# DVE takes a batch's logits one beat later, and the first expert's output weight is loaded behind its rows

## The chip, the cores and the metric

The kernel runs on one core of one Trainium2 chip. The metric is the device time of one execution in microseconds. The engines named below are TensorE (PE, matmuls), VectorE (DVE), ScalarE (ACT), GpSimd (POOL, which here issues the indirect DMAs), and SyncE (SP, which issues the plain DMAs). They run side by side and order themselves by semaphores.

## The reference

The input x is 16 sequences of 256 tokens of 256 numbers; ctx_1024 has the same shape. Three residual steps follow each other, each on the layer norm of what stands before it:

```python
x = x + _L0_attn_ref(_layernorm(x, axis=-1), ...)         # a selective state-space scan
x = x + _L0_xattn_ref(ctx_1024, _layernorm(x, axis=-1))   # dynamic time warping
x = x + _L0_ffn_ref(_layernorm(x, axis=-1), gate_kernel, w0, w1, wo)
```

The second step aligns each context sequence with its sequence by dynamic time warping and adds, for each token, the sum of the context rows that the path puts on it. The third is a mixture of 64 experts, of which each token uses two:

```python
gate_logits = jnp.einsum('te,ex->tx', x, gate_kernel)
weights, selected = jax.lax.top_k(gate_logits, TOP_K)
weights = jax.nn.softmax(weights.astype(jnp.float32), axis=-1)
...
inter = jax.nn.silu(h0) * h1          # h0, h1: the token's row by its expert's w0 and w1
out_sorted = jax.lax.ragged_dot(inter, wo, group_sizes)
```

Each expert has w0 and w1 of 256 x 512 and wo of 512 x 256, that is three arrays of 512 KB. There are 4096 tokens, so 8192 pairs of a token and an expert.

## The kernel before, in words

The stages run one after the other: the scan (`states`), the warping's cost table (`wave`), the way back through it (`trace_back`), then `expand`, `experts` and `combine`. The change touches `expand` and the first loads of `experts`.

`expand` works on one batch (256 tokens, two tiles of 128) at a time, in a software pipeline of beats. Each engine has its own instruction stream, written out by hand, in which beat b does different steps of different batches:

- PE (L1741 on): `rank(b-3)`, `logits(b-2)`, `expanded(b+1)`, `turn(b-1)`. `expanded` sums the context rows that belong to each token and adds x. `turn` transposes the normalized rows. `logits` multiplies them by the gate. `rank` counts, for every token and expert, how many tokens ahead of it chose that expert.
- ACT: `normalize(b-1)`, `far(b+2)`, `roots(b)`, `added(b+1)` (it takes the expanded sums out of PSUM), `take_turned(b-1)`.
- DVE: the masks for `expanded` of the next batch; mean and variance (`statistics`, `aggregate`) and the inverse root (`nearness`, `invert`, four small `newton` steps) of batch b; `largest` and `where` (the two largest logits of each token and their experts), `mark` and `choose` (the choice as zeros and ones) of batch b-2; two sums over the chosen, `sum_up(., 0)` and `sum_up(., 1)`, one per tile; and `pick`, `position`, `address` of batch b-3, which turn the ranks into the slots that the tokens take in a table in memory.
- POOL (`enter`, L1400): per batch, once `address` has made its slots, four indirect DMAs that scatter the tokens' numbers into the table `bucket` (L1406).
- SP: per batch, the normalized rows to memory (L1391).

Where these meet: `largest(b)` waits for `logits(b)` (L1533), `statistics(b)` waits for ACT's `added(b)`, which waits for PE's `expanded(b)`; `enter(b)` waits for `address(b)`; `rank(b)` waits for `sum_up(b, 0)`.

Behind the last batch, PE and DVE work out in turns which expert comes when (`ORDER`), POOL reads the table's filled part back (L1443) once all scatters have landed, and DVE makes the list of the rows that each expert wants (`TABLE`, L1683). POOL then gathers the first expert's rows (L1450), SP has loaded the first expert's three weights since `ORDER` (L1394). Then a barrier of all engines ends the stage.

`experts` runs over 63 experts, fullest first, wide and narrow in turns. SP waits for the first expert's rows and loads the weights of the next three (L1870, four buffers in a ring). PE transposes the rows, waits until all three weights of the expert are there (`K.w_in[r]`, L1992), and does `up` (w0, w1) and `down` (wo). The semaphore counts 16 per weight, 48 per expert, so the first `up` waits for wo too.

Of the kernel before, what the change touches and what calls it, by code (L numbers as in the profile page):

```python
# [15 lines left out]
B, L, D = 16, 256, 256  # L16
# [134 lines left out]
def expert_at(K, eng, k):  # L151
    return eng.value_load(K.order[0:1, TURN[k]:TURN[k] + 1], min_val=0, max_val=E - 1)
# [1135 lines left out]
def expand(K):  # L1288
# [6 lines left out]
    with ExitStack() as c:  # L1295
# [88 lines left out]
        real = lambda b: 0 <= b < B  # L1384
        beats = range(-2, B + 1)

        @block.sync
        def _(sp):
            for b in range(B):
                sp.wait_ge(xn_ok, b + 1)  # L1390
                sp.dma_start(K.xn_dram[b * L:(b + 1) * L, :].rearrange("(t p) d -> p t d", p=P),  # L1391
                             xn[b % 4][:, :, :]).then_inc(xn_out[b % 4], 16)
            sp.wait_ge(row_ok, ORDER)
            load_weights(K, sp, expert_at(K, sp, 0), 0)  # L1394
            for u in range(4):
                sp.wait_ge(xn_out[u], 16 * (B // 4))

# [57 lines left out]
        def _(dve):  # L1455
# [74 lines left out]
            def largest(b):  # L1530
                dve.wait_ge(l_mm, b + 1)
                for t in range(2):
                    at_most[b] = did(nc.vector.max(most[:, 2 * b + t, :], l_ps[b % 2][:, t, 0:E]))  # L1533
# [44 lines left out]
                                               op1=ALU.add).then_inc(slot_ok, 1)  # L1578

            masks(0)  # L1580
            for b in range(B + 3):
                if real(b + 1):
                    masks(b + 1)
                if real(b - 3):
                    sum_up(b - 3, 1)
                if real(b):
                    statistics(b)
                if real(b - 2):
                    largest(b - 2)
                if real(b):  # L1590
                    aggregate(b)
                if real(b - 2):
                    where(b - 2)
                if real(b):
                    nearness(b)
                if real(b - 3):
                    pick(b - 3)
                if real(b):
                    invert(b)
                if real(b - 2):  # L1600
                    mark(b - 2)
                if real(b):
                    newton(b, 0)
                if real(b - 3):
                    position(b - 3)
                if real(b):
                    newton(b, 1)
                if real(b - 2):
                    choose(b - 2)
                if real(b):  # L1610
                    newton(b, 2)
                if real(b - 3):
                    address(b - 3)
                if real(b):
                    newton(b, 3)
                if real(b - 2):
                    sum_up(b - 2, 0)

            dve.wait_ge(constant, ALL)
            nc.vector.tensor_tensor(gap[:, :], most[:, :, 1], most[:, :, 0], ALU.subtract).then_inc(top, 1)  # L1620
# [121 lines left out]
        def _(pe):  # L1742
# [39 lines left out]
                nc.tensor.matmul(to, earlier[:, :], chosen[:, ts, :], start=False, stop=True).then_inc(rank_mm, 1)  # L1782

            expanded(0)
            for b in range(B + 3):
                if real(b - 3):
                    rank(b - 3)
                if real(b - 2):
                    logits(b - 2)
                if real(b + 1):  # L1790
                    expanded(b + 1)
                if real(b - 1):
                    turn(b - 1)
# [25 lines left out]
            m.then_inc(row_mm, 1)  # L1819


def load_weights(K, sp, e, r):

    one = lambda w: w[bass.ds(e, 1), :, :].rearrange("a (c p) f -> p (a c) f", p=P)
    for w, dram in zip(K.w[r], (K.w0_dram, K.w1_dram, K.wo_dram)):
        sp.dma_start(w[:, :, :], one(dram)).then_inc(K.w_in[r], 16)


def experts(K):
# [3 lines left out]
    with ExitStack() as c:  # L1833
# [34 lines left out]
        @block.sync  # L1868
        def _(sp):
            sp.wait_ge(x_in[0], moved(0))  # L1870
            for k in range(1, WRING):
                load_weights(K, sp, expert_at(K, sp, k), k)
            for k in range(WRING, RANKS):
# [360 lines left out]
```

## Time and profile before

| | us |
|---|---|
| three runs | 1426.33, 1431.63, 1432.83 (median 1431.63) |
| the profiled execution | 1430.96 |
| its span, first to last instruction | 1429.1 |
| routing stage (`expand`) | about 771 to 915 |
| experts | about 915 to 1385 |
| combine | about 1385 to 1429 |

Busy shares of the whole span are 70% for PE, 63% for DVE, 46% for POOL and 39% for ACT, but they are averages over stages of different kinds. The times in the rows below count from the span's start.

### The profile page before, as it was taken

The numbers are of one execution on the slowest core, as the hardware profiler recorded it, in microseconds if no ns is written. First come the engines' busy times: TensorE is split into PE (matmuls) and PEld (weight loads), VectorE is DVE, ScalarE is ACT, GpSimd is POOL, SyncE is SP. The second block draws the span as 40 slices with busy tenths as digits, with TensorE's granted clock in tenths as the row PEclk, the third lists the DMA queues.
The fourth block names the chain that finished last, engine by engine and source line by source line (L and its number), as shares of the span: only waits on it lengthen the run. The fifth ranks groups of instructions, "written<-read, shape, count | busy, mean of one in ns | idle before, by whom it ended". The sixth has DMA issues, their size and how long they took to land. (4 is left out here: it accounts for less than half of the span.)

```text
span 1429.1 us, 20200 instructions
## 1 busy us (share of the span) xinstructions
PE 998.8 (70%) x6497; PEld 906.6 (63%) x6497; DVE 899.2 (63%) x2056; ACT 563.0 (39%) x1252; POOL 662.7 (46%) x605
## 2 busy tenths in 40 slices
PE   3667878777787762777003775499999998989950
PEld 1556767667677652666002664499989888888840
DVE  1999999999999950888887564133323232323217
ACT  3667787776877651443001552021111111111110
POOL 5886887878778721000100456344443434434310
PEclk9799999999999995555556996599999999999985
DMA  6544546555465511113030111588877878877629
GB/s 200 179 142 141 170 141 179 158 159 183 137 185 165 166 41 38 30 31 55 36 118 8 45 38 31 162 302 273 260 262 255 272 257 270 261 259 256 216 73 342
DMA packets 171160, 231.98 MB, mean 162 GB/s; under 512 B 42172, under 2 KB 95788, under 8 KB 170352
## 3 DMA queue, kind: packets, MB, share of 16 engines
q1 hardware_dynamic: 152924, 207.06, 46.7%
q0 software_dynamic: 11280, 19.06, 4.0%
q10 hardware_dynamic: 6852, 4.57, 1.0%
q8 instruction: 52, 0.85, 0.2%
q14 instruction: 52, 0.43, 0.1%
HBM read 202.78 MB, written 23.65 MB: 158 GB/s over the span
## 5 line engine op out<-in xcount | busy, mean ns | idle before, releaser
L856 PE MATMUL st_y_ps<-ident,st_hc 128*128 128x128 f32 x2048 | 278.7, 295 | 112.7 <-DVE st_hc L499 112.7
L856 PEld LDWEIGHTS st_y_ps<-ident,st_hc 128*128 128x128 f32 x2048 | 261.2, 207 | 134.3 <-DVE st_hc L499 133.4
L381 POOL TENSOR_TENSOR st_u<-st_dx,codes 128x1024 f32<-128x1024 f32 x128 | 299.0, 2362 | 37.5 <-DVE st_h L491 36.9
L491 DVE TENSOR_TENSOR_SCAN st_h<-st_da,st_u 128x512 f32<-128x512 f32 x256 | 297.6, 1203 | 9.6 <-POOL st_u L381 9.6
L1960 PE MATMUL mo_h<-mo_xt,w 128*128 128x128 f32 (+17 forms) x2048 | 283.8, 290 | 1.9 <-DVE mo_xt L2057 1.9
L1960 PEld LDWEIGHTS mo_h<-mo_xt,w 128*128 128x128 f32 x2048 | 273.5, 194 | 6.4 <-issue 2.5
L2063 DVE TENSOR_TENSOR mo_inter<-mo_silu,mo_h 128x128 f32<-128x128 f32 (+17 forms) x256 | 74.6, 303 | 289.0 <-ACT mo_silu L2034 231.0
L1901 POOL DMA_INDIRECT outs<-mo_o,choice x95 | 93.6, 985 | 243.8 <-DVE mo_o L2074 229.4
L622 ACT ACTIVATE st_da<-st_delta,st_a_neg 128x510 f32<-128x510 f32 x256 | 171.6, 685 | 66.9 <-DVE st_h L491 60.1
L2034 ACT ACTIVATE mo_silu<-mo_h 128x128 f32<-128x128 f32 (+17 forms) x256 | 70.6, 290 | 319.6 <-PE mo_h L1960 227.6
L499 DVE TENSOR_TENSOR st_hc<-st_h,st_cps 128x1024 f32<-128x1024 f32 x128 | 152.6, 1192 | 0.0
L1091 PE MATMUL wv_e<-wv_r,wv_shift 128*128 128x1 f32 x274 | 75.8, 347 | 54.2 <-DVE wv_r L1029 54.0
L1091 PEld LDWEIGHTS wv_e<-wv_r,wv_shift 128*128 128x128 f32 x274 | 68.5, 312 | 61.9 <-issue 60.4
L1974 PE MATMUL mo_ot_ps<-mo_inter,wo 128*128 128x190 f32 (+16 forms) x512 | 89.9, 310 | 25.1 <-DVE mo_inter L2063 21.4
L1894 POOL DMA_INDIRECT mo_xg<-xn,table x93 | 90.3, 971 | 34.5 <-issue 28.1
L1974 PEld LDWEIGHTS mo_ot_ps<-mo_inter,wo 128*128 128x128 f32 x512 | 74.7, 193 | 32.5 <-DVE mo_inter L2063 27.7
L629 ACT ACTIVATE st_cps<-codes 128x512 f32<-128x512 f32 x128 | 76.7, 599 | 40.1 <-DVE st_hc L499 39.8
L1406 POOL DMA_INDIRECT bucket<-ex_row,ex_slot x64 | 62.7, 979 | 62.1 <-DVE ex_slot L1576 44.7
L1966 PE MATMUL mo_o_ps<-wo,mo_inter 128*128 128x256 f32 x256 | 73.9, 392 | 0.0
L1081 ACT ACTIVATE wv_r<-wv_e,wv_edge_big 128x1 f32<-128x1 f32 x137 | 35.8, 261 | 64.6 <-PE wv_e L1091 64.6
L1693 ACT ACTIVATE ex_apart<-ex_col,ex_mid 128x256 f32<-128x256 f32 x32 | 14.2, 496 | 94.9 <-DVE ex_mid L1471 94.9
L1158 POOL MEMSET tb_shift<- 128x128 f32 x1 | 0.2, 206 | 110.6 <-POOLq L918 110.6
(301 smaller groups left out, 1348.5 us busy)
## 6 DMA issues: line engine op xcount, KB each, us to landing
codes<-bc SPq DMA_DIRECT2D x256, 256.0 KB, 3.9
w<-in_L_ffn_w_dram SPq DMA_DIRECT2D x128, 512.0 KB
wo<-in_L_ffn_wo_dram SPq DMA_DIRECT2D x64, 512.0 KB
co_got<-outs SPq DMA_DIRECT2D x16, 512.0 KB, 6.0
x<-in_x_dram SPq DMA_DIRECT2D x8, 512.0 KB, 9.4
st_cx<-in_ctx_dram SPq DMA_DIRECT2D x8, 512.0 KB, 4.4
dist<-st_dd SPq DMA_DIRECT2D x8, 512.0 KB, 4.8
codes<-wv_code SPq DMA_DIRECT2D x32, 128.0 KB, 3.4
```

The lines of the kernel that those rows point to most:

```text
L381: nc.gpsimd.tensor_tensor(u_sb[k % URING][:, :, :], dx[p % 2][:, :, :], over_chunks(b_sb[k % BRING]), ALU.mult).then_inc(u_ok, 1)
L491: nc.vector.tensor_tensor_scan(h_sb[k % HRING][:, dh, :], da_ps[dh][:, :], u_sb[k % URING][:, dh, :], 0.0, ALU.mult, ALU.add).then_inc(h_o ...
L499: nc.vector.tensor_tensor(hc_sb[k % RING][:, :, :], h_sb[k % HRING][:, :, :], over_chunks(c_ps[k % 2][:, :]), ALU.mult).then_inc(hc_ok, 1)
L622: nc.scalar.activation(by_batch(da_ps[dh][:, :]), by_batch(delta[p % 2][:, dh, :]), ACT.Exp, scale=a_neg[:, dh, n:n + 1]).then_inc(da_ok, 1)
L629: nc.scalar.activation(c_ps[k % 2][:, :], c_sb[k % CRING], ACT.Copy).then_inc(c_ok, 1)
L856: m = nc.tensor.matmul(y_ps[t // 2][:, t % 2, dh * P:(dh + 1) * P], hc_sb[k % RING][:, dh, t * P:(t + 1) * P], K.ident[:, :], start=False, ...
L1091: nc.tensor.matmul(e_ps[t % 4][:, 0:1], K.shift[:, :], r[:, t + 1, SW:SW + 1], start=True, stop=True).then_inc(e_mm, 1)
L1894: nc.gpsimd.indirect_dma_start(xg[k % XR][0:n, a, :], None, K.xn_dram[:, :], bass.IndirectOffsetOnAxis(ap=K.table[0:n, at:at + 1], axis=0) ...
L1901: nc.gpsimd.indirect_dma_start(K.outs_dram[:, :], bass.IndirectOffsetOnAxis(ap=K.choice[0:n, at:at + 1], axis=0), o_sb[k % XR][0:n, a, :], ...
L1960: ins = nc.tensor.matmul(h_ps[m][:, i, 0:n], K.w[r][i][:, c_, m * P:(m + 1) * P], xt[u][:, c_, 0:n], start=(c_ == 0), stop=(c_ == DC - 1))
L1974: ins = nc.tensor.matmul(ot_ps[:, c_, 0:n], K.w[r][2][:, m, c_ * P:(c_ + 1) * P], inter[m][:, 0:n], start=(m == 0 and c_ == 0), stop=(m == ...
L2063: nc.vector.tensor_tensor(inter[m][:, 0:n], silu[m][:, 0:n], h_ps[m][:, 1, 0:n], ALU.mult).then_inc(inter_ok, 1)
```

## The change

In DVE's stream the steps of a batch that follow from its logits move one beat back: `largest`, `where`, `mark`, `choose` and the first sum are of batch b-3 instead of b-2, the second sum, `pick`, `position` and `address` of batch b-4 instead of b-3. They also no longer alternate with the steps of the normalization, but stand in groups. The loop has one beat more. In PE's stream `rank` is of batch b-4 instead of b-3. ACT, POOL and the plain steps of SP keep their order in this stage.

The first expert's wo is no longer loaded behind `ORDER` with w0 and w1, but as the first load of `experts`, behind the wait for the expert's rows.

```diff
             sp.wait_ge(row_ok, ORDER)
-            load_weights(K, sp, expert_at(K, sp, 0), 0)
+            load_weights(K, sp, expert_at(K, sp, 0), 0, slice(0, 2))
...
-            for b in range(B + 3):
+            for b in range(B + 4):
                 if real(b + 1):
                     masks(b + 1)
+                if real(b - 4):
+                    sum_up(b - 4, 1)
                 if real(b - 3):
-                    sum_up(b - 3, 1)
+                    largest(b - 3)
+                    where(b - 3)
+                    mark(b - 3)
+                    choose(b - 3)
+                    sum_up(b - 3, 0)
                 if real(b):
                     statistics(b)
...
                     aggregate(b)
...
                     nearness(b)
-                if real(b - 3):
-                    pick(b - 3)
+                if real(b - 4):
+                    pick(b - 4)
+                    position(b - 4)
                 if real(b):
                     invert(b)
...
+                if real(b - 4):
+                    address(b - 4)
                 if real(b):
...
+                    for step in range(4):
+                        newton(b, step)
...
-            for b in range(B + 3):
-                if real(b - 3):
-                    rank(b - 3)
+            for b in range(B + 4):
+                if real(b - 4):
+                    rank(b - 4)
...
-def load_weights(K, sp, e, r):
+def load_weights(K, sp, e, r, parts=slice(0, 3)):
...
-    for w, dram in zip(K.w[r], (K.w0_dram, K.w1_dram, K.wo_dram)):
+    for w, dram in list(zip(K.w[r], (K.w0_dram, K.w1_dram, K.wo_dram)))[parts]:
...
             sp.wait_ge(x_in[0], moved(0))
+            load_weights(K, sp, expert_at(K, sp, 0), 0, slice(2, 3))
             for k in range(1, WRING):
                 load_weights(K, sp, expert_at(K, sp, k), k)
```

DVE's stream in a beat in the middle of the stage, before, from the row behind `largest` to the slots (`ex_most` are the largest logits, `ex_most_at` their experts, `ex_hot` and `ex_chosen` the marks, `ex_slot` the slots; `ex_mv`, `ex_near`, `ex_rough`, `ex_root`, `ex_rstd` belong to the normalization):

```order
L1498 BN_AGGR ex_mv<-ex_stats 128x2 x2
L1538 MAX_INDEX ex_most_at<-ex_most,ex_l 128x8 x2
L1503 TENSOR_SCALAR ex_near<-ex_mv 128x2
L1566 TENSOR_TENSOR ex_picked<-ex_hot,ex_rank 128x256
L1508 RECIPROCAL ex_rough<-ex_log 128x2
L1546 TENSOR_TENSOR ex_hot<-ex_expert,ex_most_at 128x256
L1515 TENSOR_TENSOR ex_root<-ex_rough 128x2
L1571 TENSOR_REDUCE ex_nth<-ex_picked 128x4
L1518 TENSOR_TENSOR ex_root<-ex_root,ex_near 128x2
L1550 TENSOR_TENSOR ex_chosen<-ex_hot 128x128
L1523 SCALAR_TENSOR_TENSOR ex_rstd<-ex_root,ex_rough 128x2
L1576 SCALAR_TENSOR_TENSOR ex_slot<-ex_most_at,ex_nth 128x4
```

The same stretch of DVE's stream now, from `largest` to the slots:

```order
L1533 MAX ex_most<-ex_l 128x8 x2
L1538 MAX_INDEX ex_most_at<-ex_most,ex_l 128x8 x2
L1546 TENSOR_TENSOR ex_hot<-ex_expert,ex_most_at 128x256
L1550 TENSOR_TENSOR ex_chosen<-ex_hot 128x128
L1560 TENSOR_TENSOR ex_prefix<-ex_prefix,ex_chosen 128x64
L1493 BN_STATS ex_stats<-x 128x6 x2
L1498 BN_AGGR ex_mv<-ex_stats 128x2 x2
L1503 TENSOR_SCALAR ex_near<-ex_mv 128x2
L1566 TENSOR_TENSOR ex_picked<-ex_hot,ex_rank 128x256
L1571 TENSOR_REDUCE ex_nth<-ex_picked 128x4
L1508 RECIPROCAL ex_rough<-ex_log 128x2
L1576 SCALAR_TENSOR_TENSOR ex_slot<-ex_most_at,ex_nth 128x4
```

Before, a row of the one kind stood between two rows of the other; now the rows from the logits to the sum (`ex_prefix`) stand together ahead of the statistics, and the inverse root's small steps, but for the reciprocal, follow the slots.

SP's stream from the first expert's weights on, before (`w_0` stands for w0 and w1 of the first expert, the first `wo` for its output weight; `w_1` for those of the second):

```order
L152 TENSOR_LOAD order [waits ro_row_ok]
L152 ISA x2
L1826 ISA
L1826 DMA w_0<-in_L_ffn_w_dram 128x2x512 x2
L1826 DMA wo<-in_L_ffn_wo_dram 128x4x256
L1295 UNCONDITIONAL_BRANCH [waits ex_xn_out2,ex_xn_out3,ex_xn_out1,ex_xn_out0]
L1868 UNCONDITIONAL_BRANCH [waits barrier_Pool_Activation_PE_DVE_SP_release]
L152 TENSOR_LOAD order [waits mo_x_in0]
L152 ISA x2
L1826 ISA
L1826 DMA w_1<-in_L_ffn_w_dram 128x2x512 x2
L1826 DMA wo<-in_L_ffn_wo_dram 128x4x256
```

And now:

```order
L152 TENSOR_LOAD order [waits ro_row_ok]
L152 ISA x2
L1814 ISA
L1814 DMA w_0<-in_L_ffn_w_dram 128x2x512 x2
L1295 UNCONDITIONAL_BRANCH [waits ex_xn_out2,ex_xn_out3,ex_xn_out1,ex_xn_out0]
L1856 UNCONDITIONAL_BRANCH [waits barrier_Pool_Activation_PE_DVE_SP_release]
L152 TENSOR_LOAD order [waits mo_x_in0]
L152 ISA x2
L1814 ISA
L1814 DMA wo<-in_L_ffn_wo_dram 128x4x256
```

The load of wo has moved past the stage's end, with its barrier, and past the wait for the expert's rows (`mo_x_in0`); a further read of the expert's number goes with it.

## Rows read from the trace of the kernel before

**Rows 1.** Busy by stretch (PE, PEld, DVE, ACT, POOL; granted clock, DMA): routing, then experts.

```profile
771.00:915.00 144.00, 88.61 (x439) 74.87 (x439) 72.64 (x439) 52.59 (x115) 68.18 (x84) 0.77 0.14 43
...
915.00:1385.00 470.00, 435.68 (x3136) 411.31 (x3136) 137.53 (x417) 85.83 (x289) 187.27 (x193) 0.98 0.77 252
```

**Rows 2.** Waits, 771 to 900 us: total us, times, longest us.

```profile
POOL bucket L1406 <- DVE ex_slot L1576: 44.7, 7, 21.5
...
DVE ex_most L1533 <- remote: 25.2, 6, 5.6
...
PEld ex_rank L1781 <- DVE ex_prefix L1560: 24.8, 8, 4.8
```

**Rows 3.** Timeline of DVE (start, duration, [idle before <-releaser]): maxima over the logits.

```profile
797.55 0.36 DVE L1533 MAX8 ex_most<-ex_l 128x8 f32<-128x64 f32 x2 [0.90 <-PE ex_l L1771]
...
806.93 0.36 DVE L1533 MAX8 ex_most<-ex_l 128x8 f32<-128x64 f32 x2 [5.36 <-remote]
...
821.15 0.36 DVE L1533 MAX8 ex_most<-ex_l 128x8 f32<-128x64 f32 x2 [3.12 <-remote]
...
833.99 0.36 DVE L1533 MAX8 ex_most<-ex_l 128x8 f32<-128x64 f32 x2 [4.88 <-remote]
```

**Rows 4.** Busy by stretch, columns as in Rows 1: behind a long wait, then undisturbed.

```profile
811.79:816.71 4.92, 4.92 (x15) 3.92 (x15) 3.29 (x23) 0.35 (x2) 3.70 (x5) 0.56 0.14 39
...
797.55:802.47 4.92, 4.29 (x27) 3.75 (x27) 4.03 (x25) 3.11 (x8) 3.70 (x5) 1.00 0.18 54
```

**Rows 5.** Timeline of PE: the logits' matmuls of the first late batch.

```profile
801.33 1.10 PE L1771 MATMUL ex_l<-gate,ex_xt 128*128 128x64 f32 x8 [0.63 <-ACT ex_xt L1718]
```

**Rows 6.** Timeline of POOL: first and last scatter of runs.

```profile
795.36 1.28 POOL L1406 DMA_INDIRECT bucket<-ex_row,ex_slot  x1 [21.54 <-DVE ex_slot L1576]
...
804.55 0.95 POOL L1406 DMA_INDIRECT bucket<-ex_row,ex_slot  x1 [0.30 <-issue]
...
809.63 1.06 POOL L1406 DMA_INDIRECT bucket<-ex_row,ex_slot  x1 [4.13 <-DVE ex_slot L1576]
...
818.64 0.96 POOL L1406 DMA_INDIRECT bucket<-ex_row,ex_slot  x1 [0.30 <-issue]
...
832.96 0.96 POOL L1406 DMA_INDIRECT bucket<-ex_row,ex_slot  x1 [0.30 <-issue]
...
878.69 0.96 POOL L1406 DMA_INDIRECT bucket<-ex_row,ex_slot  x1 [4.28 <-DVE ex_slot L1576]
...
897.64 0.96 POOL L1406 DMA_INDIRECT bucket<-ex_row,ex_slot  x1 [0.30 <-issue]
```

**Rows 7.** Timeline of DVE: one undisturbed beat.

```profile
797.97 0.06 DVE L1538 MATCH_VALUE_LOAD ex_most_at<-ex_most,ex_l 128x8 f32 x1
...
799.15 0.15 DVE L1515 TENSOR_TENSOR ex_root<-ex_rough 128x2 f32<-128x2 f32 x1
...
800.13 0.65 DVE L1486 TENSOR_SCALAR ex_on<-ex_apart,ex_reach 128x256 f32<-128x256 f32 x2
...
800.70 0.18 DVE L1560 TENSOR_TENSOR ex_prefix<-ex_prefix,ex_chosen 128x64 bf16<-128x64 bf16 x1
...
800.82 0.75 DVE L1493 BATCH_NORM_STATS2 ex_stats<-x 128x6 f32<-128x256 f32 x2
```

**Rows 8.** Timeline, all engines: from the routing tables to the first expert.

```profile
901.36 1.41 SPq L1826 DMA_DIRECT2D w<-in_L_ffn_w_dram  x2
...
908.21 1.21 POOL L1450 DMA_INDIRECT mo_xg<-xn,table  x1 [0.30 <-issue]
...
915.94 0.90 SPq L1826 DMA_DIRECT2D w<-in_L_ffn_w_dram  x2
...
917.16 3.64 PE L1960 MATMUL mo_h<-mo_xt,w 128*128 128x220 f32 x9 [0.80 <-DVE mo_xt L2057]
```

**Rows 9.** DMA engines in 40 slices: 915 to 921 us, then 900 to 910.

```profile
GB/s 0 0 0 0 0 0 0 0 0 0 0 0 0 137 123 27 14 14 14 123 341 423 437 423 382 410 382 423 492 410 341 424 382 396 369 341 396 396 376 348
...
GB/s 0 0 0 0 115 16 0 33 254 410 393 401 352 418 287 246 295 287 369 365 381 393 344 360 373 266 115 78 4 0 0 0 0 0 197 197 115 16 0 0
```

More of the change, by code:

```diff
@@ L1580, in _ @@
             masks(0)
-            for b in range(B + 3):
+            for b in range(B + 4):
                 if real(b + 1):
                     masks(b + 1)
+                if real(b - 4):
+                    sum_up(b - 4, 1)
                 if real(b - 3):
-                    sum_up(b - 3, 1)
+                    largest(b - 3)
[3 more added lines that the diff above has]
+                    sum_up(b - 3, 0)
                 if real(b):
                     statistics(b)
-                if real(b - 2):
-                    largest(b - 2)
-                if real(b):
                     aggregate(b)
-                if real(b - 2):
-                    where(b - 2)
-                if real(b):
                     nearness(b)
-                if real(b - 3):
-                    pick(b - 3)
+                if real(b - 4):
+                    pick(b - 4)
+                    position(b - 4)
                 if real(b):
                     invert(b)
-                if real(b - 2):
-                    mark(b - 2)
+                if real(b - 4):
+                    address(b - 4)
                 if real(b):
-                    newton(b, 0)
-                if real(b - 3):
[L1605 to L1617, printed above, removed]
+                    for step in range(4):
+                        newton(b, step)
             dve.wait_ge(constant, ALL)
@@ L1784, in _ @@
             expanded(0)
-            for b in range(B + 3):
-                if real(b - 3):
-                    rank(b - 3)
+            for b in range(B + 4):
+                if real(b - 4):
+                    rank(b - 4)
                 if real(b - 2):
```

## The prediction

> **What bounds the kernel now.** I read the stretches first, then the waits of the stage that the change touches, then single engines there. The stage that expands, normalizes and routes (771 to 915 us, [rows 1]) has no engine that is full: in 144 us TensorE (PE) is busy for 88.6, DVE for 72.6, POOL for 68.2. The next stage is different: PE is busy for 435.7 of 470 us, so it is paced by PE and whatever delays its first expert delays its end by as much.
>
> So the routing stage must be bound by waiting. In its waits [rows 2] POOL waits 44.7 us, 7 times, for DVE's slots; 21.5 of these are the first slot. DVE waits 25.2 us, 6 times, for a batch's logits, with no releaser that the profile can name ("remote"). The reader is to see where these six lie. In an undisturbed beat DVE picks up the logits after 0.90 us of idling ([rows 3], 797.55) and a beat takes 4.92 us, of which DVE is busy for 4.03 [rows 4]. The next batch's logits are taken only at 806.93, after 5.36 us, though their matmuls started at 801.33 and took 1.10 [rows 5], so they end at 802.43: their signal is 4.5 us late. What happened in between is on POOL [rows 6]: it issued eight scatters back to back, from 795.36 to 805.50. The late signal arrived 1.43 us after the run's end. The next late one arrived at 821.15, 1.55 after the run that ended at 819.60; the one after it at 833.99, 0.07 after 833.92.
>
> From this I take the mechanism on which everything rests. A signal of PE that is due within about 5.5 us of the start of a run of scatters comes on time (797.55 is 2.2 us into the run, and the statistics at 800.82 [rows 7], which need PE's sums through ACT, are 5.5 us into it). One that is due after about 7 us (802.43) is held until the run ends. DVE then has no logits, so makes no slot, so POOL runs dry, which ends the run, which frees the signal. It is a limit cycle. Per cycle POOL handles two batches (8 scatters, 10.1 us) and idles some 4 us (4.13 in [rows 6]). Six such cycles lie between the first scatter at 795.36 and the last run's start at 878.69, 83.3 us or 13.9 per two batches; the last run has four batches' scatters, 16, and ends at 898.60. The table that starts the experts follows from there.
>
> The Trainium skill ("SBUF — State Buffer", Who interferes with whom) says that PE and ACT never wait on anyone in access to SBUF. By it the run would leave PE alone and the six waits would be a plain latency; the rows show otherwise, since the waits end with the runs. That rule's result is the first rival below.
>
> **The change part by part.** *DVE's order.* No operation is added or removed but the loop's one further beat: the same maxima, indices, sums and slots are issued, grouped. Two effects.
>
> First, the start: the first slot comes one beat later. One beat is 4.92 us, and the slot now stands ahead of four small operations on the normalization instead of nearly behind them (0.15 each [rows 7]), so the first run starts about 4.92 - 0.6 = 4.3 later, less up to 0.5 that the ramp's waits give back: 795.36 + 3.9 = 799.2.
>
> Second, the cycle. DVE uses logits that PE made a beat earlier. When the signals stop, about 7 us into a run, DVE still holds one batch of logits that came on time, and makes one further slot. So a run has three batches instead of two: 12 scatters, 12 x 1.27 - 0.3 = 15.0 us. Then it stalls as before. After the release DVE must run from the largest of the held batch through index, mark, choice, sum, statistics, pick and position to the next slot, one behind the other: that is the beat's 4.03 without the masks (0.65), the other sum (0.18) and the four small operations (0.45 net), plus about eight places where an operation now stands right behind the one it reads. There the row shows 0.06 (797.91 to 797.97 [rows 7]) instead of an overlap of about 0.07, so 8 x 0.12 = 1.0. Together 3.7. With the release at 0.07 to 1.55 after the run, POOL's gap is 3.8 to 5.3; I take 4.7, near the later releases, of which there are more. Cycle: 15.0 + 4.7 = 19.7 for three batches, 6.6 each against 6.95 before.
>
> Four cycles make 12 batches, then the last four run through (19.9 us, as before): 799.2 + 4 x 19.7 + 19.9 = 897.9, against 898.60, so -0.7. With gaps of 3.8 and 5.3 it is 894.3 and 900.3, -4.3 and +1.7. The higher end is nearer, as a longer gap also lets PE's clock fall: in the stretch from 811.79 the granted clock is 0.56 [rows 4], 2.4 GHz turning to 1.2, right behind a held beat, and PE is then busy the whole 4.92 us. I take 0 for the stage: what the third batch per run wins is spent on the later start.
>
> *Ranks.* The rank matmuls move one beat later in PE's order. They read sums that are then a beat old, so PE no longer waits for DVE's sum (24.8 us, 8 times [rows 2]). This gain I cost at nothing: these waits lie within the held beats, where PE's successor DVE is stalled anyway, and what is late next is the held logits. If the holds vanish, it is part of the first rival.
>
> *Output weight.* It takes one 512 KB load out of the three that are issued from 901.36 on [rows 8]. All of those are in flight while DVE and POOL still make the table, and the gather of rows starts at 908.21, 5 us behind the end of the weights' issue (901.36 + 1.41 = 902.77). Nothing waits for these weights there, so removing one gains nothing that I can see. It now is issued as the next stage's first load, behind the barrier, where the first load stands at 915.94. Full flow there sets in at 918.0 and stays at 340 to 440 GB/s in the slices of 0.15 us [rows 9]; 0.52 MB at 400 GB/s are 1.3 us, so it is in at 919.3, and with the signal at 919.4. PE's first up matmul, which waits for all three weights, started at 917.16. So +2.3. From below: if the flow starts as soon after the issue as at 902.0 behind 901.36 (the other row of [rows 9], slices of 0.25 us), it is in at 917.9, +0.8. From above, with the second gather beside it and a slower start, 919.9, +2.8. I take +2.3, from the row that stands at that very place. As PE paces the experts it goes through to the end. The three experts behind it get their weights one load later, 1.3 us; 470 us for 63 experts are 7.5 each, so the second is not wanted until some 7 us after the first, and that delay is hidden.
>
> The Trainium skill ("DMA: Bandwidth & Descriptors", Specifications) gives about 0.6 us to the first byte of a load from this queue; by it the load would be in 0.1 ahead of 918, and the sum would have +0.8 here. The rows at 915.94 show about 2 us.
>
> *Sum*, against the profiled execution's 1430.96 us (span 1429.1): 0 + 2.3 = +2.3, 1433.3; with the higher end of the cycle nearer, I say 1433.5. The median of the runs shown is 1431.63, 0.7 above that execution and well inside what cannot be told.
>
> **Rivals.**
>
> *The extra beat hides the late signals.* If the lateness is bounded (4.5 us, as at 806.93) and not tied to the run's length, a beat of slack covers it. DVE would then run at its own chain, about 4.03 + 1.0 = 5.1 us per beat, and POOL at four scatters, 5.07. The last scatter would end at 799.2 + 15 x 5.1 + 5.1 = 880.8, -17.8; with the weight's +2.3 the time is 1415.5. For it: six of the waits are all under 5.6 us. Against: each ends when a run of scatters ends, and with no gaps there would be no run's end.
>
> *Shorter gaps.* The holds remain, but the release comes at the run's end at once and the slot is nearly ready, so a gap is 2.5 us: 799.2 + 4 x 17.5 + 19.9 = 889.1, -9.5 + 2.3: 1423.8.
>
> *The hold strikes the statistics instead.* This one is slower. In the new order the slot stands behind the statistics, which need PE's sums of that same beat through ACT. If those of the third beat are held (they are due just behind the logits, and 5.5 us into a run is the latest that I see on time), the third slot does not come, runs stay at two batches, and the later start and the longer gap are paid with nothing for them. Six runs of 10.1 + 4.7 us and the last four batches: 799.2 + 88.8 + 19.9 = 907.9, +9.3; with +2.3 it is 1442.5. With the old gap of 3.8 it is 902.5, +3.9, 1437. It decides at the point where the third batch's sums fall beyond the 5.5 to 7 us.
>
> *The weight's move costs nothing*, if the load lands before PE's copy is ready: then the forecast is 1431.2, inside its own range.
>
> **How the numbers follow.** Forecast 0.47, its own range 1429 to 1437; first rival 0.23; shorter gaps 0.12; statistics 0.18. About 0.5% (7.2 us) is what a measurement of this kernel can tell from no change, so faster is below 1424.4: the first rival and half of the shorter gaps, 0.29. Slower is above 1438.8: two thirds of the last rival and a little of the forecast's tail, 0.14. Same is the rest, 0.57. The range for 8 in 10 goes from 1416, which takes in most of the first rival, to 1440, which leaves the upper half of the last one out.
>
> **What would show it.** Right: runs of 12 scatters with gaps of 4 to 5 us, DVE idle before the largest or the statistics for 4 to 7 us four times, ended by the run's end; the first scatter near 799, the last one's end near 898; PE's first up near 919.4, 2.3 us behind the copy of its input. The first rival would show one run of 64 scatters with no remote wait before the maxima; the last one runs of eight with DVE waiting at the statistics. Wrong altogether would be a last scatter before 885 or after 910, or a first up that does not wait.

## The result, and the profile after

The changed kernel is slower: a median of 1445.92 us over its runs (1439.24 to 1451.82), against 1435.81 us for the kernel before, measured beside it in the same period (1426.33 to 1439.36; the 1431.63 above was the median of the first three of these). The ratio is 1.0078, with a 95% interval of 1.0053 to 1.0103. The profiled execution took 1441.60 us, its span 1439.8 us, 10.7 more than before. That is outside the range that was forecast, and on the other side of "no change".

The waits of the routing stage after the change, 771 to 912 us, columns as in [rows 2]:

```profile
POOL bucket L1406 <- DVE ex_slot L1576: 51.0, 11, 24.5
...
PEld ex_l L1759 <- ACT ex_xt L1706: 24.0, 10, 6.1
ACT x L1710 <- remote: 21.7, 3, 7.4
DVE ex_stats L1493 <- ACT x L1710: 19.7, 7, 4.6
...
DVE ro_my_rank L1618 <- remote: 7.6, 1, 7.6
...
PEld ex_rank L1769 <- DVE ex_prefix L1560: 3.6, 1, 3.6
...
DVE ex_most L1533 <- remote: 2.1, 1, 2.1
```

The 25.2 us in which DVE waited for logits are gone but for one wait of 2.1, and so are PE's waits for DVE's sums, 24.8 us [rows 2], but for one of 3.6. But they did not become time. Without a releaser that the profile can name, it is now ACT that waits, for PE's expanded sums, and behind it DVE before the statistics. POOL waits longer for slots than before, and 11 times instead of 7. A lower clock has no part in it: over the first 100 us of the stage TensorE's granted clock is 0.87 before and 0.88 after.

POOL's scatters after (columns of the timeline as in [rows 3], the kernel before in [rows 6]), from the middle of the stage and the last one:

```profile
799.79 1.21 POOL L1406 DMA_INDIRECT bucket<-ex_row,ex_slot  x1 [24.52 <-DVE ex_slot L1576]
...
819.77 0.95 POOL L1406 DMA_INDIRECT bucket<-ex_row,ex_slot  x1 [2.34 <-DVE ex_slot L1576]
...
825.07 0.96 POOL L1406 DMA_INDIRECT bucket<-ex_row,ex_slot  x1 [0.53 <-DVE ex_slot L1576]
...
828.87 0.96 POOL L1406 DMA_INDIRECT bucket<-ex_row,ex_slot  x1 [0.30 <-issue]
834.87 0.96 POOL L1406 DMA_INDIRECT bucket<-ex_row,ex_slot  x1 [5.04 <-DVE ex_slot L1576]
...
841.68 0.96 POOL L1406 DMA_INDIRECT bucket<-ex_row,ex_slot  x1 [2.05 <-DVE ex_slot L1576]
...
903.29 0.96 POOL L1406 DMA_INDIRECT bucket<-ex_row,ex_slot  x1 [0.31 <-issue]
```

A run of eight (its two fours are 0.53 us apart) ends at 829.83, then comes a gap of 5.04 us, four scatters, a gap of 2.05, and the next eight from 841.68. From 812.67 on this repeats every 22.2, 21.9 and 22.4 us: three batches in 22 us, 7.4 each, against 6.95 before. What happens in the long gap is seen when the timelines of PE, ACT and DVE are put side by side:

```profile
825.42 0.59 PE L1740 MATMUL ex_e<-x,ident 128*128 128x256 f32 x2
...
826.13 0.35 DVE L1533 MAX8 ex_most<-ex_l 128x8 f32<-128x64 f32 x2
...
826.34 0.22 PE L1770 MATMUL ex_rank<-ex_chosen,ex_earlier 128*128 128x128 bf16 x1
...
831.30 0.60 ACT L1710 ACTIVATE x<-ex_e 128x512 f32<-128x512 f32 x1 [7.14 <-remote]
...
831.93 0.75 DVE L1493 BATCH_NORM_STATS2 ex_stats<-x 128x6 f32<-128x256 f32 x2 [3.96 <-ACT x L1710]
...
834.45 0.14 DVE L1576 SCALAR_TENSOR_TENSOR ex_slot<-ex_most_at,ex_nth 128x4 int32<-128x4 uint32 x1
```

PE finished the expanded sums at 826.01. ACT got them at 831.30, 1.47 us after the run of scatters ended. DVE took its logits at 826.13 without waiting, as intended, then stood before the statistics until 831.93, and came to the slot at 834.45, where POOL's gap ends.

The end of the stage and the start of the experts after, all engines:

```profile
897.10 0.23 DVE L1610 SCALAR_TENSOR_TENSOR ro_key<-ex_e,ro_tie 128x64 f32<-128x64 f32 x1 [4.46 <-remote]
...
905.50 0.15 DVE L1618 COPY ro_my_rank<-ex_e 64x1 f32<-64x1 f32 x1 [7.57 <-remote]
...
907.89 0.22 DVE L1627 CAST order<-ex_xt_ps 128x64 int32<-128x64 f32 x1
...
922.56 0.97 PE L1935 MATMUL mo_xt_ps<-ident,mo_xg 128*128 128x128 f32 x4 [9.46 <-PEq L1295]
...
923.12 0.39 SPq L1814 DMA_DIRECT2D wo<-in_L_ffn_wo_dram  x1
...
927.27 7.00 PE L1949 MATMUL mo_h<-mo_xt,w 128*128 128x220 f32 x24 [3.74 <-DMA wo<-in_L_ffn_wo_dram]
```

Here the profile names the weight as what the first up matmul waits for; before, it was PE's input, after 0.80 us [rows 8]. The DMA engines between 922 and 928 us, in slices of 0.15 us, show the load (before: the first row of [rows 9]):

```profile
GB/s 0 0 0 0 0 0 0 0 0 0 0 0 0 0 34 48 130 55 0 0 20 212 355 375 396 375 396 369 451 430 403 430 396 328 341 423 410 369 341 410
```

To compare kernels, the next table counts from each kernel's first mask on DVE, with which the stage's pipeline begins (772.96 before, 774.41 after; the stages ahead of it are the same and differ by such amounts between executions). The columns are the first scatter's start, the last one's end, the start of the first expert's transposes, and its first up matmul. All are single rows of the timelines, less the first mask's. The last column is the time against the kernel before, with its interval, from the timed runs. One of e2's ten executions, 1526.58 us at a granted clock of 0.691 where its others have 0.85 to 0.86, was in a slow state and is left out of its ratio.

| kernel | first scatter | last scatter ends | transposes | first up | ratio |
|---|---|---|---|---|---|
| before | 22.40 | 125.64 | 142.44 | 144.20 | 1 |
| after | 25.38 | 129.84 | 148.15 | 152.86 | 1.0078 (1.0053 to 1.0103) |
| e1 DVE's order alone | 26.42 | 131.11 | 146.55 | 148.32 | 1.0061 (1.0039 to 1.0083) |
| e2 weight alone | 21.91 | 123.86 | 140.58 | 145.25 | 1.0020 (1.0005 to 1.0035) |
| e3 alternating | 27.13 | 133.16 | 149.25 | 151.02 | 1.0055 (1.0036 to 1.0074) |
| e4 long fill | 22.61 | 116.73 | 131.48 | 133.25 | 0.9934 (0.9912 to 0.9956) |
| e5 short fill | 22.60 | 121.87 | 139.33 | 141.10 | 1.0001 (0.9987 to 1.0016) |
| e6 changed, long fill | 26.44 | 121.80 | 136.62 | 141.09 | 0.9982 (0.9970 to 0.9993) |
| e7 fill every second | 21.63 | 124.41 | 140.61 | 142.38 | 1.0004 (0.9991 to 1.0017) |
| e8 slot first | 24.89 | 125.63 | 140.60 | 142.36 | 1.0003 (0.9987 to 1.0018) |
| e9 fill of 2 KB | 22.60 | 128.85 | 144.71 | 146.48 | 0.9990 (0.9964 to 1.0015) |
| e10 fill of 1 KB | 21.94 | 126.69 | 143.13 | 144.90 | 0.9985 (0.9957 to 1.0012) |
| e11 more matmuls | 21.84 | 130.54 | 148.03 | 149.80 | one run, 1439.11 us |
| e12 fill of 3 KB | 21.87 | 121.56 | 136.65 | 138.42 | 0.9975 (0.9959 to 0.9991) |

The routing stage of the kernel before varies by about 2 us between executions (e2 has the same one up to the table), so smaller differences in the columns are not read. Of the 10.7 us between the two spans, 1.45 lie ahead of the stage, 5.7 in the routing up to the transposes (4.2 up to the last scatter, the rest behind it), 2.95 in the first up matmul's further lag (4.71 behind the transposes instead of 1.76), and 0.6 behind.

### The profile page after: what moved, and what is told of

It reads as the page before. It is cut to its first block and busy times, and to the rows that moved or that the text cites. A ratio compares the mean times of both kernels' runs of the same rounds, so it can differ in the third digit from the quotient of the medians.

```text
span 1439.8 us, 20204 instructions
## 1 busy us (share of the span) xinstructions
PE 995.6 (69%) x6497; PEld 904.7 (63%) x6497; DVE 914.0 (63%) x2056; ACT 561.3 (39%) x1252; POOL 661.7 (46%) x605
```

## The experiments

The theory after seeing the trace: two separate losses add. In routing, a run of scatters holds PE's signals as before, and the new order lets the hold strike a step that stands ahead of the slot. At the experts the weight is late. The rivals are that DVE's grouping of dependent steps is what costs, and that the held signals have nothing to do with POOL.

**e1: DVE's order and the ranks alone.** The weight is loaded early again:

```diff
-            load_weights(K, sp, expert_at(K, sp, 0), 0, slice(0, 2))
+            load_weights(K, sp, expert_at(K, sp, 0), 0)
...
-            load_weights(K, sp, expert_at(K, sp, 0), 0, slice(2, 3))
```

> DVE's new order and the later ranks alone; the first expert's output weight is loaded with the other two again. In the profiles the changed kernel's first expert's transposes start 7.2 us later than before and its first up matmul a further 2.95 us later. Theory (two separate losses that add): the transposes start 6 to 9 us later than before, the up matmul follows them as closely as before, and the time is 6 to 8 us (0.5%) over the kernel before, some 3 us under the changed one. Rival (the weight's move also shortened the table's reading, so that undoing it costs something there): as slow as the changed kernel or slower, +10 us or more.

Measured 1.0061 (1.0039 to 1.0083), some 8 us on the 1418 us that the kernel before took beside it. The transposes start 6.0 us later than in e2, whose routing is that of the kernel before and which ran in the same period (4.1 later than in the table's row of before). The first up follows them by 1.77 us, as before:

```profile
923.21 0.97 PE L1934 MATMUL mo_xt_ps<-ident,mo_xg 128*128 128x128 f32 x4 [9.47 <-PEq L1295]
924.98 5.33 PE L1948 MATMUL mo_h<-mo_xt,w 128*128 128x220 f32 x14 [0.80 <-DVE mo_xt L2045]
```

**e2: the weight alone.** The kernel before, with the first expert's wo loaded late as in the change (the lines of e1's diff put back, and `load_weights` with `parts`).

> The weight's move alone, with DVE's and PE's order as before. Theory: the last scatter ends near 898.6 us as before, the first up matmul waits 2.5 to 3.5 us for the weight, and the time is +3 us (0.2%). Rival (the experts have slack that swallows it): the first up is late by 3 us, but the end is within 1 us of before.

Measured 1.0020 (1.0005 to 1.0035), 2.8 us. PE's timeline shows the same wait as in the changed kernel:

```profile
917.30 0.96 PE L1947 MATMUL mo_xt_ps<-ident,mo_xg 128*128 128x128 f32 x4 [9.51 <-PEq L1295]
921.97 7.75 PE L1961 MATMUL mo_h<-mo_xt,w 128*128 128x220 f32 x24 [3.70 <-DMA wo<-in_L_ffn_wo_dram]
```

4.67 us from the transposes to the first up are 2.9 more than before, and the 2.8 us in time give no sign that the experts win any of it back (the interval reaches from 0.7 to 5.0 us). 0.61% and 0.20% add to 0.81%, against 0.78% for both: two separate losses, as the theory has it.

**e3: the later steps, but alternating.** DVE's loop of the kernel before with every `b - 3` made `b - 4` and every `b - 2` made `b - 3`; `rank` of batch b-4; the weight early.

```diff
-                if real(b - 2):
-                    largest(b - 2)
+                if real(b - 3):
+                    largest(b - 3)
                 if real(b):
                     aggregate(b)
...
```

> The same delay of one beat on DVE and in the ranks, but DVE's two kinds of steps alternate as they did before, and the weight is loaded early as before. Theory (held signals of PE decide, and the later slot stands behind the statistics, which need PE's sums of the same beat): the runs of scatters stay at 8 and 4, DVE's long waits lie before the statistics, and the last scatter ends between 901 and 908, +4 to +9 us in time. Rival (it is the grouping of dependent operations, which makes an undisturbed beat 5.2 to 5.3 us instead of 4.92): the beat returns to 4.9, and the last scatter ends before 898, so no slower than before.

Measured 1.0055 (1.0036 to 1.0074), the same as e1. DVE's beat of 5.2 us is gone, the loss is not. DVE's waits are mainly before the statistics, 18.3 us with ACT as the releaser and 11.7 in which it waited for nothing that the profile shows:

```profile
DVE ex_stats L1493 <- ACT x L1722: 18.3, 11, 6.0
...
DVE ex_stats L1493 <- issue: 11.7, 4, 3.4
```

So it is the delay of the steps by one beat that costs, not their grouping.

**e4: a break in POOL's runs.** The kernel before, with work on POOL behind each batch's four scatters that issues no DMA:

```diff
                             row[:, t, i:i + 1], None).then_inc(placed, 16)
+                if b:
+                    pool.wait_ge(pool_raw, len(ROOMS) + 1 + b)
+                nc.gpsimd.memset(pause[:, :], 0.0).then_inc(pool_raw, 1)    # pause: 128 x 1024 float32
```

> The kernel before, with a fill of 4 KB per partition on POOL behind each batch's four scatters (about 1 us of work that issues no DMA). Theory (a back-to-back run of scatters holds PE's signals, so a break in it frees them): no wait for logits longer than 2 us is left before the maxima, one batch takes 5.1 us plus the fill, some 6.3, and the last scatter ends near 895, 4 us sooner than before, -0.2%. Rival (the run only counts as one as long as POOL is busy, with whatever): two batches per run of 12.5 us and a gap of 4, last scatter near 919, +20 us. Third possibility (the lateness has nothing to do with POOL): the waits of 3 to 5.6 us stay where they were, six of them, and the last scatter ends some 3 us later than before.

Measured 0.9934 (0.9912 to 0.9956): 0.66% faster than the kernel before, with more work on POOL. POOL's timeline shows the fill between two batches' scatters, the waits from 771 to 912 us what is left of them:

```profile
800.98 0.97 POOL L1412 MEMSET ro_pause<- 128x1024 f32 x1
802.12 1.07 POOL L1407 DMA_INDIRECT bucket<-ex_row,ex_slot  x1 [0.17 <-issue]
```

```profile
POOL bucket L1407 <- DVE ex_slot L1580: 21.7, 1, 21.7
...
DVE ex_most L1537 <- PE ex_l L1775: 16.8, 11, 2.9
```

No unnamed wait is left before the maxima. Three of ACT's are, 6.0 us in all, the longest 2.9, so the break frees most of PE's signals and not every one. POOL waits for a slot once, for the first; after that it works without a gap at 6.0 us per batch, and the last scatter ends 9 us sooner. (Where the expectations of later runs give 119.7 us for this kernel's last scatter, they took the row of the table's reading behind it; it is 116.7, and the comparisons below use that.)

**e5: a short break.** As e4 with `pause` of 8 columns.

> The kernel before with a fill of 32 bytes per partition (instead of 4 KB) behind each batch's four scatters, and the wait for the fill before the next one. The long fill cost 1 us per batch (6.0 us per batch, last scatter 119.7 us after the stage's first mask instead of 125.6) and left no held logits. Theory 1 (any other instruction on POOL ends the run): no long waits before the maxima either, a batch costs 5.1 + 0.3 to 0.4, the last scatter ends near 22.5 + 15 x 5.45 + 5.1 = 109.5 us after the first mask or, if the pipeline's own beat with its slow clock is longer (5.9 us in the run with the long fill), 116; -0.8 to -1.5% in time. Theory 2 (POOL must really be idle of DMAs for most of a microsecond): the waits for held logits come back, six or seven of them, last scatter between 124 and 129, as slow as before.

Measured 1.0001 (0.9987 to 1.0016). The fill takes 0.14 us on POOL's timeline, and in the waits the held logits are back:

```profile
804.13 0.14 POOL L1412 MEMSET ro_pause<- 128x8 f32 x1
```

```profile
DVE ex_most L1537 <- remote: 24.0, 6, 4.8
```

So another instruction alone does not end a run; the break must have a length.

**e6: the changed kernel with the long break.** The lines of e4 in the changed kernel.

> The changed kernel with the long fill (about 1 us) behind each batch's four scatters. Theory (held signals are what the later logits were to hide, and with them gone the added beat is a plain delay): 6 us per batch, first scatter 3 to 5 us later than in the kernel before with the same fill, last scatter 123 to 125 us after the first mask instead of 119.7; with the weight's 3 us it is 7 to 8 us slower than the kernel before with the fill, so -0.1 to -0.3% against the kernel before. Rival (the later logits do help once nothing is held): at most 3 us slower than the kernel before with the fill (the weight alone), -0.45% or better.

Measured 0.9982 (0.9970 to 0.9993). No unnamed wait is left here on any engine. So with nothing held, the changed order ends its scatters at 121.80 us, 5.1 later than e4, though POOL waits only for the first slot too, as its waits from 771 to 912 us show. The first scatter comes 3.8 us later, and nothing is won for it. With the weight's wait (4.47 us from the transposes to the first up) this kernel is 0.48% behind e4. The theory said 7 to 8 us in the end; 0.0048 of 1418 is 6.8.

```profile
POOL bucket L1407 <- DVE ex_slot L1580: 25.6, 1, 25.6
```

**e7: the long break behind every second batch.**

```diff
-                if b:
-                    pool.wait_ge(pool_raw, len(ROOMS) + 1 + b)
-                nc.gpsimd.memset(pause[:, :], 0.0).then_inc(pool_raw, 1)
+                if b % 2:
+                    if b > 1:
+                        pool.wait_ge(pool_raw, len(ROOMS) + 1 + b // 2)
+                    nc.gpsimd.memset(pause[:, :], 0.0).then_inc(pool_raw, 1)
```

> The kernel before with the long fill behind every second batch only, so that runs of eight scatters stay. Theory (the length of the run decides): PE's signals are held in the second half of each run, six or so waits of 2 us or more before the maxima or the statistics, last scatter within 4 us of before's 125.6, time within 0.3% of before. Rival (the fill, or its wait, helps in another way, for instance by setting POOL and DVE apart): half of the long fill's gain or more, -0.3% or better, without such waits.

Measured 1.0004 (0.9991 to 1.0017), with the waits of the kernel before, here from 771 to 912 us:

```profile
DVE ex_most L1538 <- remote: 23.5, 6, 4.8
```

The length of a run decides, as the theory says, and the fill shows no other merit.

**e8: the slot ahead of the statistics.** The order of e1, with the three steps to the slot moved up:

```diff
+                if real(b - 4):
+                    pick(b - 4)
+                    position(b - 4)
+                    address(b - 4)
                 if real(b):
                     statistics(b)
                     aggregate(b)
                     nearness(b)
-                if real(b - 4):
-                    pick(b - 4)
-                    position(b - 4)
-                if real(b):
                     invert(b)
-                if real(b - 4):
-                    address(b - 4)
...
```

> The changed order of DVE, weight loaded early, but pick, position and address of batch b-4 stand ahead of the statistics of batch b instead of behind them. This tries the step at which the prediction failed. Theory 1 (the third slot of a run is late because it stands behind the statistics, whose sums are held): the slot now comes, runs of 12 scatters, last scatter 4 us or more sooner than in the run with DVE's new order alone (131.1 us after the first mask), time within 0.3% of the kernel before. Theory 2 (the slot needs the batch's ranks, which PE makes behind those same sums, so they are held as well): DVE waits 3 to 5 us before pick instead of before the statistics, runs stay at 8 and 4, last scatter 128 to 133, +0.4 to +0.8%.

Measured 1.0003 (0.9987 to 1.0018): the routing's loss is gone, the last scatter ends at 125.63 instead of 131.11. But neither theory is right in full. DVE now waits before `pick`, for the ranks, and POOL's runs stay at eight and four (some of the eights with a gap of 0.9 us in the middle). First the waits from 771 to 912 us, then the timeline of DVE and POOL at the end of a long gap:

```profile
DVE ex_picked L1566 <- remote: 7.5, 5, 2.0
```

```profile
824.14 0.42 DVE L1566 TENSOR_TENSOR ex_picked<-ex_hot,ex_rank 128x256 f32<-128x256 bf16 x1 [1.38 <-remote]
825.05 0.16 DVE L1576 SCALAR_TENSOR_TENSOR ex_slot<-ex_most_at,ex_nth 128x4 int32<-128x4 uint32 x1
...
825.48 0.96 POOL L1406 DMA_INDIRECT bucket<-ex_row,ex_slot  x1 [2.37 <-DVE ex_slot L1576]
```

The third slot does not come within the run in this order either, since PE makes the ranks right behind the expanded sums that the same beat of DVE reads, and they are held with them. What changes is the way from the release to the slot. Here it is 0.9 us (824.14 to 825.05), and POOL's gap is 2.4; in the changed kernel ACT's copy, the statistics and all that follows lie between, 831.30 to 834.45, 3.2 us, and the gap is 5.0.

**e9, e10, e12: how long must the break be?** As e4 with 512, 256 and 768 columns, for instance:

```diff
-        pause = sb("ro_pause", [P, 1024])
+        pause = sb("ro_pause", [P, 768])
```

> The kernel before with a fill of 2 KB per partition behind each batch's scatters, half of the long one (about 0.5 us). The short fill (0.13 us) left the held signals as they were, the long one (0.97) freed them at 6.0 us per batch. Theory 1 (half a microsecond frees them too): 5.6 us per batch, last scatter some 5 us sooner than with the long fill, -0.8 to -1.1% against the kernel before. Theory 2 (the break must last longer than about a scatter's 0.96 us): the waits for held logits come back, six or so, and the time is that of the kernel before within 0.2%.

> As the last, with 1 KB per partition (about 0.28 us). Theory 1 (any fill longer than the 0.30 us in which POOL issues a scatter): near 5.4 us per batch, or what the pipeline's own beat allows, -0.8 to -1.3%. Theory 2: held signals, within 0.2% of the kernel before. If the half fill frees and this one does not, the bound lies between 0.3 and 0.5 us of fill.

> The kernel before with a fill of 3 KB per partition behind each batch's scatters (about 0.75 us, between the 0.55 us that left the signals held and the 0.97 that freed them). Theory 1 (0.75 us is enough): 5.8 us per batch, no waits for held logits of 2 us or more, last scatter some 3 us sooner than with the long fill's 116.7 us after the first mask, time 0.7 to 0.9% under the kernel before. Theory 2 (it takes nearly a scatter's length): four to six such waits, last scatter 123 to 129, time within 0.2% of the kernel before.

The fills take 0.55, 0.34 and 0.76 us. Measured 0.9990 (0.9964 to 1.0015), 0.9985 (0.9957 to 1.0012) and 0.9975 (0.9959 to 0.9991). So there is no sharp bound. With 0.76 us three gaps remain on POOL besides the first wait, with 0.55 and 0.34 six, with 0.97 none; only the last has the full gain, 0.76 has 0.25% instead of 0.66, and the time of the two shorter ones cannot be told from no change. The waits with 0.76 us:

```profile
POOL bucket L1407 <- DVE ex_slot L1580: 30.2, 4, 21.0
...
DVE ex_most L1537 <- remote: 3.0, 1, 3.0
```

**e11: more matmuls on PE, runs as short as in e4.**

```diff
                 if real(b - 1):
                     turn(b - 1)
+                if real(b - 2):
+                    for _ in range(24):
+                        nc.tensor.matmul(rank_ps[b % 2][:, 3, 0:1], ones[:, :], ones[:, 0:1], start=True, stop=True)
```

> The kernel before with the long fill (which freed the signals), and 24 matmuls of one column per beat more on PE, whose results nobody reads; they take some 1.3 us of PE's free 1 to 2 us per beat. Theory 1 (what counts is how many instructions PE has begun since the run's start: 52 per beat, loads and matmuls, 100 with these): with four scatters per run, some 80 instructions fall in a run, signals are held again in the runs of four, DVE's waits before the maxima or the statistics of 1 us or more are there in most beats, and the batch takes over 6.5 us. Theory 2 (what counts is the time since the run's start, 5.5 to 7 us): the runs of four, 5.1 us, are still too short, no held signals, 6.0 to 6.4 us per batch.

One run of 1439.11 us, where the kernel before had a median of 1432.92 beside it. The breaks are there (0.97 us behind each four scatters), and the signals are held all the same; the last scatter ends at 130.54, 13.8 us later than in e4. The waits from 771 to 912 us:

```profile
DVE ex_most L1537 <- remote: 22.2, 6, 4.8
```

```profile
803.77 0.36 DVE L1537 MAX8 ex_most<-ex_l 128x8 f32<-128x64 f32 x2 [3.23 <-remote]
```

So, as far as one run goes, the time since the run's start is not what counts alone: with POOL's runs as short as in e4, more instructions on PE bring the holding back. The traces of before and after say the same when PE's instructions (matmuls and weight loads, 52 per beat) are counted from the start of a run's first scatter to the start of the matmul that gives a signal, for all sums, turned rows, logits and ranks for which the receiver stood idle. Those with up to 57 in the kernel before and 61 in the changed one came within 0.04 us of the matmul's end (two of them 0.8 us behind it), but for one, which was 1.65 us late at 56 in the last, long run. Even one that was 7.1 us into its run came on time (49 instructions, 843.80 before, where PE had run at half clock from 836.6 on and so had begun less). Those with 65 to 104 were 2.2 to 5.3 us late, the earliest of them 6.24 us into its run; in the last run one at 64 was 1.26 us late.

This count does not carry over to runs with breaks. The logits of e11 that DVE took at 803.77 had come from matmuls that ended at 801.40, 2.0 us into a run of four and with 18 of PE's instructions begun in it, and were 2.37 us late. So a break of 0.97 us does not set the count back to nothing, and a limit on how fast PE's signals get through while scatters are issued would fit as well as a count; no run separates the two. The Trainium skill ("TensorE: Matmul & The Clock Gate", in the table ahead of its first section) gives TensorE's queue a depth of 64. The count within a run of eight lies near it; no run here shows that the queue is what holds the signals.

## Why the prediction was wrong

*What bounds the kernel.* Right, and now shown by removal: the routing stage is bound by signals of PE that arrive about when POOL's run of scatters ends (e4, e5, e7). The first rival, 1415.5 us by hiding the waits behind a beat, did not occur. The sentence of the Trainium skill that the prediction set beside it ("SBUF — State Buffer", Who interferes with whom: PE and ACT never wait on anyone) is about access to SBUF, and the runs do not test that; PE's signals wait on POOL's runs all the same, 25.2 us in the kernel before.

*The start.* First scatter at 799.2 forecast, 799.79 measured in an execution that began the stage 1.45 us later. Right within 0.9 us.

*The cycle: the step that failed.* The prediction said that DVE, holding one batch of logits that came on time, "makes one further slot. So a run has three batches instead of two: 12 scatters". The logits were indeed there. But a slot needs more than logits. DVE's stream puts the statistics of batch b ahead of it, which wait for sums that PE makes in the same beat, and it needs the ranks, which PE makes right behind these sums. Both are past the point at which PE's signals are held: the sums at 826.01 are 6.24 us into their run and came 5.3 us late. Runs were 8 and 4, with gaps of 4.6 to 5.1 and 2.0 to 3.0 instead of one of 4.7, 22 us per three batches instead of 19.7, and the stage, put at 0 in the sum, lost 5.7 us up to the transposes. e8 shows both halves: with the slot ahead of the statistics the runs stay as they are, so the 12 came in neither order, and the time returns to that of the kernel before, so the place behind the statistics is what cost the 0.6%.

*The third rival* named this mechanism and its place, with 0.18 and 1442.5 us; the profiled execution took 1441.60. Its numbers were not right one by one. It had 7.4 us per batch for the first 12 and the last scatter 9.3 us later; measured are 11 batches in 79.4 us (799.79 to 879.23), 7.2 each, a last run of five batches instead of four, and a last scatter only 4.2 us later. Behind it the stage lost 1.5 us more in the order of the experts, which no term of the sum had. Two signals for it were held under the last run, which is 20 scatters long instead of 16 (4.46 and 7.57 us of unnamed waits on DVE, the first released within the run, the second at 905.50 after the run's end at 904.25). The kernel before has two such waits too (6.4 and 2.3 us), but its order was ready before POOL could read the table; here POOL waited 4.13 us for the order. In e1 this order was ready before the last scatter and the transposes still came 4.1 us later than before. The rest of the coincidence is the 1.45 us ahead of the stage.

What would have told the rivals apart was in the rows. The signals on time reached 5.5 us into the run, where the prediction's own reading put "about 5.5 us" as safe and 7 us as held; it then let the third batch's sums, due one beat of 4.92 us later than the second's, count as not needed. The scale itself was off as well: the sums that ended at 843.80 in the kernel before came on time 7.1 us into their run (e11 has what fits better). Following one slot back through every wait in DVE's stream, instead of only the wait that the change was made for, gives the hold.

*Ranks.* Costed at nothing, and PE's waits for DVE's sums are gone indeed, but for 3.6 us; PE now waits 24.0 us for ACT's transposed rows, 10 times, in the same holds.

*The weight.* +2.3 forecast, +2.95 measured in the changed kernel, 2.9 in e2, 0.20% in time. Mechanism and place right, the size a little short. The load was issued 0.56 us behind the transposes (0.54 was read from the load that stood there before), and full flow set in about 2.0 us after the issue, as in [rows 9]. The load's own packets can be told in the trace, 512 of 1 KB on the queue of SP's loads: the first starts at 924.17 and the last ends at 926.76, 3.64 us behind the issue, where the prediction had 3.4. The first up started at 927.27, 0.51 us later, where the prediction allowed 0.1. Removing the load from the earlier place gained nothing, as forecast: from the last scatter's end to the transposes it is 16.7 us in e2 and 16.8 in the kernel before.

The prediction set about 2 us against the Trainium skill's 0.6 us to the first byte ("DMA: Bandwidth & Descriptors", Specifications). That compares full flow with a first byte. The first packet started 0.67 us after the issuing instruction's end (923.50) here, and 0.66 in the kernel before (916.33 to 916.99), so the trace agrees with the page; what the sum needed was the later full flow.

*The chances.* 0.14 for slower by over 0.5% was too little for a mechanism that only needed one of two signals of the same beat to be late.

## What to carry to other kernels

When a step is moved a beat later to get away from a late signal, follow its result through the in-order stream: whatever stands ahead of it there, and every other input, must be as early as the one that was made so. Cure the lateness before hiding it: here a fill of a microsecond between groups of scatters gave 0.66%, and with it the later beat was only a delay. A load that moves behind a barrier costs its whole latency, issue to last byte and signal, less what runs beside it, if the first matmul needs it: here 4.15 us, of which 2.95 were lost.

## What the runs showed of the hardware

In the kernel before and the changed one, back-to-back indirect DMAs issued by POOL delay PE's signals. PE's matmuls go on in the trace, but their ends there are modelled, so it does not show whether a matmul or only its signal is late. In the runs of eight scatters, 10.1 us, of these two kernels, signals with 65 or more PE instructions begun since the run's first scatter came 2.2 to 5.3 us late. All six late logits of the kernel before came 0.07 to 1.60 us after the run's end; in the changed kernel one signal came 1.37 us ahead of it (808.49), and in the last, long run three came in its middle (887.89, 891.44, 897.10). A break in the run of 0.97 us frees all logits and leaves three unnamed waits, all of ACT (e4), 0.76 does in part, 0.14 does not, and with 0.34 and 0.55 the gain cannot be told from none. With 24 matmuls more per beat 0.97 us is not enough (e11, one run). What in the chip does this stays open; a longer fill was not tried.
